# A reordering of the attention stage and of the hand-over to the experts, in a fused attention and expert kernel

**Trace summary.** How to read it: one execution, slowest core, us unless ns; L and a number is a source line. 1 busy time by engine, 2 the same in 40 slices (tenths; PEclk the granted TensorE clock), 3 DMA queues, 4 the chain that set the end, 5 groups by cost and what they waited for, 6 DMA issues and landing times.

```text
span 363.6 us, 8196 instructions
## 1 busy us (share of the span) xinstructions
PE 343.1 (94%) x2463; PEld 319.5 (88%) x2464; DVE 252.2 (69%) x657; ACT 217.3 (60%) x438; POOL 169.0 (46%) x216
## 2 busy tenths in 40 slices
PE   7899999999989989999989999999999999999970
PEld 7798778778869689999988999999999999999960
DVE  4565788869799868979966665666656665567850
ACT  1432557456425557999387678667866686655450
POOL 3490611655817327178665424532454235424751
PEclk9999999999999999999999999999999999999996
DMA  8963354443523463173253233312331233112210
GB/s 279 387 202 108 102 188 163 130 131 153 183 86 111 136 194 105 47 206 61 47 119 60 16 58 58 48 16 50 58 53 16 42 44 41 30 17 31 29 14 0
DMA packets 25820, 34.70 MB, mean 95 GB/s; under 512 B 2976, under 2 KB 22336, under 8 KB 25792
## 3 DMA queue, kind: packets, MB, share of 16 engines
q0 software_dynamic: 7664, 12.67, 17.3%
q1 hardware_dynamic: 13776, 17.48, 15.2%
q10 hardware_dynamic: 4352, 4.20, 3.9%
HBM read 22.17 MB, written 12.56 MB: 96 GB/s over the span
## 4 chain that ended last, share of the span: by engine, by line
PE 76%; DMA 6%; DVE 5%; POOL 4%; issue 4%; ACT 1%; SPq 1%; DVEq 0%; ACTq 0%; POOLq 0%
PE banks L1421 8%; PE banks L1402 8%; PE banks L1420 8%; PE banks L1422 8%; PE banks L1403 8%; PE banks L1404 8%; PE banks L1230 8%; PE banks L1205 3%; PE banks L1253 3%; PE banks L1378 2%; PE banks L1399 2%; PE banks L1400 2%; DMA row_shift<-in_L_ffn_b 2%; POOL rows_by_expert L418 1%; DMA ctx_ring<-in_ctx 1%
## 5 line engine op out<-in xcount | busy, mean ns | idle before, releaser
L1420 PE MATMUL banks<-w2hi,hidden_hi 128*128 x280 | 78.9, 282 | 0.5 <-DVE hidden_lo L992 0.3
L1421 PE MATMUL banks<-w2lo,hidden_hi 128*128 x280 | 79.1, 283 | 0.0
L1422 PE MATMUL banks<-w2hi,hidden_lo 128*128 x280 | 79.1, 282 | 0.0
L1402 PE MATMUL banks<-xhat_hi,w1hi 128*128 128x256 f32 x256 | 73.8, 288 | 2.2 <-DVE rank L858 1.3
L992 DVE TENSOR_TENSOR hidden_lo<-hidden,hidden_hi 128x512 fp32r<-128x512 f32 (+1 forms) x76 | 48.6, 653 | 39.0 <-ACT hidden_hi L610 39.0
L1403 PE MATMUL banks<-xhat_lo,w1hi 128*128 128x256 f32 x256 | 72.4, 283 | 0.0
L1404 PE MATMUL banks<-xhat_hi,w1lo 128*128 128x256 f32 x256 | 72.4, 283 | 0.0
L455 POOL TENSOR_TENSOR y_gated<-y_shifted,gates_tile 128x256 f32<-128x256 f32 x35 | 31.9, 911 | 78.6 <-DVE y_shifted L1014 76.5
L464 POOL DMA_INDIRECT out<-y_gated,tokens_tile x35 | 57.4, 1641 | 15.7 <-issue 15.7
L623 ACT ACTIVATE hidden<-banks,b_tile 128x256 f32<-128x256 f32 x128 | 53.3, 467 | 17.1 <-PE banks L1404 16.7
L1420 PEld LDWEIGHTS banks<-w2hi,hidden_hi 128*128 128x128 f32 x280 | 53.2, 190 | 1.0 <-issue 1.0
(11 more groups left out here) (218 smaller groups left out, 646.1 us busy)
## 6 DMA issues: line engine op xcount, KB each, us to landing
rows_in<-rows_by_expert SPq DMA_DIRECT2D x16, 261.0 KB, 3.7
w1raw<-in_L_ffn_w POOLq DMA_DIRECT2D x4, 1024.0 KB, 6.6
w_stage<-in_L_ffn_w ACTq DMA_DIRECT2D x16, 256.0 KB, 3.0
x_ring<-in_x SPq DMA_DIRECT2D x4, 512.0 KB, 5.4
ctx_ring<-in_ctx SPq DMA_DIRECT2D x4, 512.0 KB, 4.7
residual_ring<-in_x SPq DMA_DIRECT2D x4, 512.0 KB, 7.9
out<-residual_ring SPq DMA_DIRECT2D x4, 512.0 KB, 2.6
rows_by_expert<-blank_row SPq DMA_DIRECT2D x6, 261.0 KB, 4.7
```

What stands on the lines that cost most here:

```text
L1402: mm(dst, w1hi[:, r, c, w], xhi[:, r, c, :], start=(c == 0), stop=False)
L1420: mm(dst, hh, whi, start=(h == 0), stop=False)
L1421: mm(dst, hh, wlo, start=False, stop=False)
L1422: last = mm(dst, hl, whi, start=False, stop=(h == HC - 1))
```

**Starting point.**

- time, median of 3 runs: 365.07 us (364.99 to 365.44)
- the profiled execution: 365.66 us, span 363.6 us
- granted TensorE clock, mean: 0.99 of full speed
- busy: PE, DVE, ACT, POOL: 343.1, 252.2, 217.3, 169.0 us

**Computes.**

```python
def xattn(queries, keys, values, wq, wk, wv, wo):      # 16 heads of 16 features, on layernorm(x), ctx, ctx
    Q, K, V = heads(queries @ wq), heads(keys @ wk), heads(values @ wv)
    corr = irfft(rfft(Q) * conj(rfft(K)), n=512)       # over the tokens
    top_vals, top_idx = top_k(corr, 6)
    w = softmax(top_vals)
    out = sum(w[..., i, None] * roll_of(V, top_idx[..., i] % 16) for i in range(6))
    return merge(out) @ wo

def ffn(x, w1, b1, w2, b2, wr, br):
    topk_vals, topk_idx = top_k(x @ wr + br, 2)
    gates = softmax(topk_vals)
    h = gelu(einsum('nd,edh->enh', x, w1) + b1[:, None, :])
    y = einsum('enh,ehd->end', h, w2) + b2[:, None, :]
    c = einsum('eh,ehd->ed', gelu(b1), w2) + b2
    return einsum('nk,nkd->nd', gates, y[topk_idx] - c[topk_idx] + c.sum(axis=0))

x = x + xattn(layernorm(x), ctx, ctx, wq, wk, wv, wo)
x = x + ffn(layernorm(x), w1, b1, w2, b2, wr, br)
```

**Patch.** No operation of the computation is added or removed; orders, buffers and waits change.

- K of batch 0 is projected before x of batch 0 is transformed.
- `ctx_wo` of a batch runs in the batch before (that of batch 0 ahead of the first `inverse`). The transposed mixing matrix gets another bank.
- The transposed rows of batches 0 to 2 are kept in the buffer of folded x and no longer in that of the correlation.
- The norm of x of batches 0 and 1 is shared by VectorE and ScalarE, ctx of batch 1 is folded by VectorE, ctx of batch 3 earlier by GpSimd; x and ctx of batches 2 and 3 are loaded and normed earlier.
- In VectorE's program `add_att` stands ahead of `route`; in the last batch `stats_x1` stands behind `row_shift_first`. ScalarE's order follows.
- b2, which `row_shift_first` needs, is loaded ahead of tile 0.
- Parts of `unmoved` (gelu(b1) times w2) move in TensorE's program.

```diff
@@ -214,6 +217,15 @@
 
         def log_bank(b):
             return LOGL if b == B - 1 else LOG
+
+        def mix_bank(b):
+            return INV + 1 if b == B - 1 else QEV
+
+        def k_turn(b, eo):
+            return 4 * b + (1 + eo if b == 0 else 1 + 2 * eo)
+
+        def q_turn(b, eo):
+            return 4 * b + (3 + eo if b == 0 else 2 + 2 * eo)
 
         s_cst, s_wqk, s_wvo, s_wr, s_b1, s_b2, s_w1 = [sem(n) for n in
             ("rest_of_constants_in", "wq_wk_in", "wv_wo_in", "wr_br_in", "b1_in", "b2_in", "w1_in")]
...
@@ -328,23 +342,23 @@
                 n = len(slots(t))
                 sp.dma_start(xg[:, r, 0:n, :], rows[bass.ds(a, n * P), :].rearrange("(s p) c -> p s c", p=P)).then_inc(s_xg[r], 16)
 
+            load_x(3)
+            load_ctx(2)
+            load_ctx(3)
             for b in range(B - 1):
-                if b + 2 < B:
-                    load_x(b + 2)
-                    load_ctx(b + 2)
                 x1_out(b)
                 if b + 2 < B:
                     load_residual(b + 2)
+            sp.wait_ge(s_fc, B)
+            sp.wait_ge(s_inv, 2 * B)
+            sp.wait_ge(s_corr, 2 * B)
+            sp.wait_ge(s_cwo, 2 * B)
+            sp.dma_start(kb[:, :, :], b2.partition_broadcast(P)).then_inc(s_b2, 16)
             sp.wait_ge(s_table, 1)
             for r in range(2):
                 sp.wait_ge(s_scat[r], 16 * 2 * NI * (NEB // 2))
-            sp.wait_ge(s_fc, B)
-            sp.wait_ge(s_inv, 2 * B)
-            sp.wait_ge(s_corr, 2 * B)
             load_tile(0, 0, 0, True)
             load_tile(1, 1, 0, True)
-            sp.wait_ge(s_cwo, 2 * B)
-            sp.dma_start(kb[:, :, :], b2.partition_broadcast(P)).then_inc(s_b2, 16)
             x1_out(B - 1)
             load_tile(2, 0, 1)
             load_tile(3, 1, 1)
...
@@ -425,22 +441,23 @@
             rsqrt(0, mv, vare, rstd, nmr, s_mv, s_rstd, s_xn)
             load_w1(0)
             rsqrt(1, mv, vare, rstd, nmr, s_mv, s_rstd, s_xn)
-            fold_ctx(1)
             load_w1(1)
             step(nc.gpsimd.memset(blank[:, :, :], 0.0))
             nc.gpsimd.memset(blank[:, :, D:D + 1].bitcast(I32), NOBODY).then_inc(s_blank, 1)
             nc.gpsimd.memset(sofar[:, 0, :], 0.0).then_inc(s_blank, 1)
             pool.wait_ge(s_cst, 16)
             cross_spectrum(0)
+            rsqrt(2, mv, vare, rstd, nmr, s_mv, s_rstd, s_xn)
             for b in range(B):
                 if b + 1 < B:
                     cross_spectrum(b + 1)
+                if b == 0:
+                    rsqrt(3, mv, vare, rstd, nmr, s_mv, s_rstd, s_xn)
                 if b + 2 < B:
-                    rsqrt(b + 2, mv, vare, rstd, nmr, s_mv, s_rstd, s_xn)
-                    if b + 2 != 2:
-                        fold_ctx(b + 2)
                     load_w1(b + 2)
                 rsqrt(b, mv2, vare2, rstd2, nmr2, s_mv2, s_rstd2, s_xhat)
+                if b == 0:
+                    fold_ctx(3)
                 if b:
                     scatter(b - 1)
 
...
                 act.wait_ge(ready, b + 1)
-                for i in range(NI):
+                for i in blocks:
                     last = nc_act(dst[:, i, 0:D], src[:, i, :], ACT.Identity, bias=m[:, i, :], scale=r[:, i, :])
                 last.then_inc(done, 1)
 
             def norm_x(b):
-                normed(b, xn[:, b % 2, :, :], xn[:, b % 2, :, :], rstd, nmr, s_rstd, s_xn)
+                blocks, done = {0: (range(2, NI), s_half), 1: (range(0, 2), s_xn)}.get(b, (range(NI), s_xn))
+                normed(b, xn[:, b % 2, :, :], xn[:, b % 2, :, :], rstd, nmr, s_rstd, done, blocks)
 
             def from_bank(use, dst):
                 act.wait_ge(s_dfull, use + 1)
...
@@ -555,7 +573,7 @@
 
             def copy_mix(b):
                 act.wait_ge(s_mt, b + 1)
-                nc_act(mixt[:, :, :], ps[:, INV, 0:D], ACT.Copy).then_inc(s_mtc, 1)
+                nc_act(mixt[:, :, :], ps[:, mix_bank(b), 0:D], ACT.Copy).then_inc(s_mtc, 1)
...
@@ -630,49 +648,48 @@
                     split_x(t + 1, 1 - r)
                 gelus(t, r)
 
+            norm_x(0)
             front(0, 0)
             load_w2(0)
+            copy_k(0)
             front(0, 1)
             norm_x(1)
-            copy_k(0)
             front(1, 0)
             front(1, 1)
             act.wait_ge(s_b1x, 1)
             nc_act(b1t[:, :, :], ps[:, INV + 1, 0:E * HC], ACT.Copy).then_inc(s_b1t, 1)
+            copy_ctx_wo(0)
             evens_copy(0)
             exp_top(0)
+            norm_x(2)
             for b in range(B):
                 if b + 1 < B:
                     copy_k(b + 1)
-                if b == B - 1:
+                if b:
                     copy_xhat(b - 1)
-                    split_w2(4 * b)
-                    copy_ctx_wo(b)
+                split_w2(4 * b)
+                if b == 0:
+                    act.wait_ge(s_b1t, 1)
+                    nc_act(gam[:, :], b1t[:, :, :], ACT.Gelu).then_inc(s_gam, 1)
+                    act.wait_ge(s_gam, 1)
+                    nc_act(gamhi[:, :], gam[:, :], ACT.Copy).then_inc(s_gamhi, 1)
+                copy_value_wo(b, (0,))
+                copy_mix(b)
+                copy_value_wo(b, (1,))
+                if b + 1 < B:
+                    copy_ctx_wo(b + 1)
+                else:
                     act.wait_ge(s_w1, 16 * E)
                     act.wait_ge(s_table, 1)
                     act.wait_ge(s_kq, 4 * B)
                     act.wait_ge(s_prod, 2 * B)
                     split_w1(0, 0, True)
-                else:
-                    split_w2(4 * b)
-                if 0 < b < B - 1:
-                    copy_xhat(b - 1)
+                split_w2(4 * b + 1)
                 if b == 0:
-                    act.wait_ge(s_b1t, 1)
-                    nc_act(gam[:, :], b1t[:, :, :], ACT.Gelu).then_inc(s_gam, 1)
-                    act.wait_ge(s_gam, 1)
-                    nc_act(gamhi[:, :], gam[:, :], ACT.Copy).then_inc(s_gamhi, 1)
-                if b < B - 1:
-                    copy_ctx_wo(b)
-                split_w2(4 * b + 1)
-                copy_value_wo(b, (0,))
-                copy_mix(b)
-                copy_value_wo(b, (1,))
-                if b + 2 < B:
-                    norm_x(b + 2)
+                    norm_x(3)
+                if b:
+                    exp_gap(b - 1)
                 split_w2(4 * b + 2)
-                if b:
-                    exp_gap(b - 1)
                 if b + 2 < B:
                     evens_copy(b + 1, (0,))
                     front(b + 2, 0)
...
@@ -777,8 +796,6 @@
                     v.tensor_tensor(prods[:, eo, 2:4, :], q, ks[:, eo, ::-1, :], ALU.mult).then_inc(s_prod, 1)
 
             def top_lags(b):
-                if b >= 2:
-                    dve.wait_ge(s_log, b - 1)
                 for c in range(DC):
...
@@ -1094,14 +1111,21 @@
             stats_x(0)
             fold_ctx_early(0)
 
-            dve.wait_ge(s_rstd, 1)
-            for i in range(NI):
-                last = v.tensor_scalar(xn[:, 0, i, :], xn[:, 0, i, :], mv[:, i, 0:1], rstd[:, i, :], ALU.subtract, ALU.mult)
-            last.then_inc(s_xn, 1)
+            def norm_half(b, blocks, done):
+                dve.wait_ge(s_rstd, b + 1)
+                for i in blocks:
+                    last = v.tensor_scalar(xn[:, b, i, :], xn[:, b, i, :], mv[:, i, 0:1], rstd[:, i, :],
+                                           ALU.subtract, ALU.mult)
+                last.then_inc(done, 1)
+
+            norm_half(0, range(0, 2), s_xn)
             fold_x(0)
             stats_x(1)
+            fold_ctx_early(1)
+            norm_half(1, range(2, NI), s_half)
             fold_x(1)
             products(0)
+            stats_x(2)
             dve.wait_ge(s_blank, 2)
             dve.wait_ge(s_wr, 32)
             dve.wait_ge(s_cst, 16)
...
@@ -1109,16 +1133,17 @@
             for b in range(B):
                 if b + 1 < B:
                     products(b + 1)
+                split_w2(4 * b)
                 if b == B - 1:
                     first_table()
-                split_w2(4 * b)
-                if b + 2 < B:
-                    stats_x(b + 2)
+                if b == 0:
+                    stats_x(3)
                 if b:
                     choose(b - 1)
                 if b == 0:
                     fold_ctx_early(2)
-                split_w2(4 * b + 1)
+                if b < B - 1:
+                    split_w2(4 * b + 1)
                 if b + 2 < B:
                     fold_x(b + 2)
                 if b == 0:
@@ -1126,16 +1151,17 @@
                     v.tensor_tensor(gamlo[:, :], gam[:, :], gamhi[:, :].bitcast(F32), ALU.subtract).then_inc(s_gamlo, 1)
                 if b == B - 1:
                     split_w1(0, 0)
+                    split_w2(4 * b + 1)
                     add_att(b)
-                    stats_x1(b)
                     take_in(0, 0, 0, True)
                     split_x(0, 0)
                     row_shift_first()
```

(130 more changed lines are left out.)

4 lines of the change are left out of this document (2 added, 2 removed).

**Forecast.** TensorE was taken to bound the attention stage; the 2.1 us gain would be spent in front of tile 0, then the second tile would lose about 1 us, giving 366.0 us, range 363.2 to 367.8.

**Effect.** Slower: a run takes 1.8% more time than it did.

| | before | after |
|---|---|---|
| time, median | 365.11 us (364.99 to 365.44, 4 runs) | 371.62 us (370.72 to 373.35, 4 runs) |
| the profiled execution | 365.66 us, span 363.6 us | 373.35 us, span 371.2 us |
| last matmul ends at | 352.39 us | 358.83 us |

The changed kernel is slower: ratio 1.0185, 95% interval 1.0161 to 1.0209, or 6.5 us by the medians. The profiled execution of after is the slowest of its four, so what its trace shows (6.44 us at the last matmul, 1.25 us more behind it) is a little more than the medians do.

What follows compares the result with a forecast made beforehand.

Steps and rivals of the forecast that it cites:

- The head gains 0.5 us.: Start, batch 0: projecting K between its transforms fills a 1.68 us gap, but Q's projection waits for copied spectra; 0.5 us counted.
- The other two waits that were to go, 0.52 and 1.06 us: TensorE, attention stage: waits for folded context of batch 3 and prefix of batch 1 vanish; with the start, 2.1 us gained.
- Ctx times wo of batch 3, ahead of the attention product of batch 2, makes that product end 1.4 us later.: End of attention stage: a 3.46 us group stands ahead, less 2.1 us gained, so the product ends 1.4 us later.
- The rank of batch 2, for which TensorE waits in tile 0, comes near 133.5 us, where it was, so that up to there the gain is merely spent.: Tile 0: lags start some 3 us later, row shift loses its 2.25 us wait, rank stays near 133.5 us.
- The statistics of batch 3 behind the row shift make the gelus late and cost about 1 us at the second tile.: Expert stage: statistics about 3.8 us later, 2.32 us slack, gelus 1.5 us later; TensorE's second tile waits about 1 us.
- A loss at the second tile, and nothing further.: Expert stage: the wait of about 1 us at TensorE's second tile is the last loss named before the 366.0 us forecast.
- A wait costs its length.: Whole kernel, unstated: removable TensorE waits entered as 1.68, 0.52 and 1.06 us, with no term for the clock.
- The rivals.: Attention into expert stage: VectorE and scatters keep ahead of TensorE, 2.1 us stay won, 363.0 us; chance of faster 0.28.

**Why the time rose, and why the prediction missed its size.**

**The cause.** In the attention stage TensorE looks like the bound, with hardly a gap, but at its end it is not: VectorE's row of work, with ScalarE and GpSimd in between, sets when the expert stage can go on. That row runs from the attention product of batch 2 over its statistics, the lags of batch 3, the first table, the choice of batch 2 and the splits of w2 and w1 (their parts in the split format) to the split rows of tile 0, the first tile of the expert stage, and to the rank of batch 2 (the places of its rows), for which TensorE stops once more inside tile 0. In the changed kernel it begins 1.7 us later (the product ends at 106.57 us, before at 104.86; 0.64 us of this is a late first transform, which no other trace with this start shows) and is 1.2 us longer, so the first expert tile starts at 133.57 us instead of 130.63. The rank comes at 135.75 us instead of 133.43, and TensorE goes on behind it at 135.95 us instead of 133.65. What TensorE had won earlier is waited away in pieces, and two stretches at half clock stand behind them.

By the trace 2.9 us more waiting and 2 x 1.7 us of half clock make 6.3 of the 6.44 us by which the last matmul ends later. By place, TensorE is 2.3 us behind at the rank, 3.1 at tile 1 (half clock), 4.3 at tile 3 (late gelus), 5.75 at tile 5 (a wait of 2.26 us instead of 0.81) and 7.2 at tile 6 (half clock); 0.8 us come back behind it, where a wait of 0.83 us for a split of w1 is gone.

That the row counts was shown by shortening it: with four of VectorE's splits of w2 cut to a column (about 2.4 us less) the stretch from the attention product to the first tile was 1.9 us shorter, TensorE went on behind the rank at 133.39 us, both stretches at half clock were gone from the trace, and the time fell from 371.62 to 369.0 us. This is 2.6 of the 6.5 us. TensorE's own order counts beside it, but only together with the rest. With the orders of VectorE and ScalarE put back the kernel took 369.95 us; with a group of gelu(b1) times w2 moved ahead of a wait of 3.8 us as well, 370.38, as another wait of 3.3 us opened; with ctx times wo of batch 3 put back in place of that, 369.62; with both, 367.45. By the traces the group, where it stood before, filled TensorE's time while VectorE's row ran.

**Point by point.**

- *The head gains 0.5 us.* It gained nothing. From the first transform to the end of the projections of batch 0 both kernels take 14.2 us: one wait of 1.7 us was exchanged for two for copied spectra, 0.78 and 0.69 us. The other two waits that were to go, 0.52 and 1.06 us, did go. That TensorE could still come 1.04 us earlier to the prefix of batch 1 (seen in the kernel of 367.45 us), as a head of 0.5 and a wait of 0.52 us would have it, is luck: the other half came in small pieces elsewhere.
- *Ctx times wo of batch 3, ahead of the attention product of batch 2, makes that product end 1.4 us later.* Right in kind: 1.71 us in this trace, 1.0 to 1.3 us in three others that keep this order (both kernels with filling matmuls and the one with short splits). But it was no loss to be had back alone: with this group alone put back the kernel took 373.45 us, as TensorE then waited 1.67 us for the choice of batch 1 and a stretch at half clock followed.
- *The rank of batch 2, for which TensorE waits in tile 0, comes near 133.5 us, where it was, so that up to there the gain is merely spent.* This step failed. That TensorE depends on the rank there was right, but the rank came at 135.75 us, 2.3 us later. The lags of batch 3 began 3.5 us later (some 3 were expected), the wait of 2.25 us for b2 went as expected, but VectorE waited longer for ScalarE in the row: 1.11 us for a split of w2, now ahead of the first table, 0.95 for one of w1 and 0.39 for the rows of tile 0, 2.45 us in all, where before its waits there, b2 aside, were 1.05 us. These hand-overs between VectorE and ScalarE were left out of the sum. On TensorE the transposes of batch 2, moved ahead of 24 matmuls, waited 1.72 us for rows being normed; TensorE waited again behind them, so this did not set the start of tile 0.
- *The statistics of batch 3 behind the row shift make the gelus late and cost about 1 us at the second tile.* Right in kind and size: from tile 1 to tile 3 TensorE fell 1.2 us further behind, and with the old orders of VectorE and ScalarE it did not there. The statistics themselves came 6.2 us later, not 3.8, since the row ahead of them was late already.
- *A loss at the second tile, and nothing further.* The sum ended too soon. The rows of tile 5 were waited for 2.26 us instead of 0.81, and the second stretch at half clock followed. That the late routing of the last batches makes the rows of tile 5 late fits the order of the work; no run separates it.
- *A wait costs its length.* This was never said, but all terms were priced so, and two stretches at half clock lost 3.4 us of matmul time. In the trace of the kernel before no wait was followed by such a stretch, so no row warned of it.

**The rivals.** Undoing the orders of VectorE and ScalarE took off 1.7 us, that and the group of ctx times wo 2.0 us, and both with the swap on TensorE 4.2 us (367.45 us). The last 2.5 us by medians (367.45 over 364.91 of the kernel before beside it) belong to what was left of the change: the order at the start, the earlier loads and folds, the earlier b2, and on TensorE the earlier ctx times wo of batches 0 to 2, the `logits` behind the first half of `value_wo`, and the prefix of batch 2 behind the attention product of batch 3. In its trace TensorE came 1.04 us earlier to a choice of VectorE's that came no earlier, waited 1.94 us instead of 1.06, and ran the next matmuls at half clock; a second stretch at half clock stood behind a wait of 1.8 us for tile 5. So the early gain was not kept there. Which of these parts makes the 2.5 us was not tried. It is not the clock, as six of this kernel's nine executions had the clock of the kernel before and took 2.4 us more by their median.

**What stays open.** The price of a stretch at half clock was not isolated by an edit. Filling the waits with 15 useless matmuls took away one of the two stretches and moved the other, and the time stayed at 371.75 us; where tile 0 ran at full clock, TensorE waited 0.68 us for the rank instead, so part of the stretch there lay in time that would have been waited. The nine executions just named give an estimate: the three at the lower clock took 1.9 us more by their medians, for two stretches that lose 3.4 us of matmul time in the trace. The kernel with the four short splits still takes 3.7 us more than before; the late statistics explain some 1.7 us of it in the trace, for the rest no run stands.

**What to carry to other kernels.**

An engine that is busy without a gap is the bound only up to the next hand-over: before pricing a saving there, follow the row of the engine that hands over, and with it each wait on a third engine inside the row. Time saved ahead of a row that has not become shorter comes back as idle time, and here stretches at half clock stood behind it. When one engine's order is undone and the same wait shows up at another place, look for the row behind it, and for the work that used to fill the wait: two moves that gained 0.3 us and nothing alone took off 2.5 us together. And look at every execution's clock before a trace is taken for the median: here the trace of the fastest variant showed two stretches at half clock, and six of its nine executions had the higher mean clock of a kernel without them.

**What the runs showed of the hardware.**

- Behind single waits of 1.67, 1.81, 1.93, 1.94, 2.26, 3.29 and 3.77 us, in six kernels, the granted clock went to 0.5 (1.2 GHz) for about 3.4 us, beginning when matmuls were running again, up to 2 us after the wait (102.2 us: wait over; 103 us: half clock). The same came behind smaller waits: 0.68, 0.31 and 1.31 us between 126.7 and 133.6 us in the changed kernel.
- The length of the wait does not settle it. No such stretch stood behind single waits of 1.68 us in the kernel before, 1.72 us in the changed kernel and 1.92 us with the orders of VectorE and ScalarE put back. Waits of 1.33, 0.69, 0.55 and 0.28 us around tile 0 to tile 2 were followed by a stretch with ctx times wo of batch 3 put back (148 us), and 1.33, 0.70, 0.58 and 0.28 us with the four short splits were not. Of nine executions of one kernel three had the lower mean clock (0.979 to 0.980), six did not (0.986 to 0.991).
- The four matmuls of 512 columns behind a wait of 1.94 us took 3.64 us instead of 1.96.
- Some small operations of VectorE took longer while GpSimd worked elementwise on the cross spectrum (99.5 to 103.8 us): in the kernel with ctx times wo of batch 3 and the orders of VectorE and ScalarE put back, four sums of the chosen experts took 1.71 us at 100.47 us and a split of w2 2.27 us at 102.10 us; in the changed kernel, when GpSimd stood idle, 0.75 us at 126.56 us and 0.68 us at 130.54 us. Others in the same stretch did not (a comparison of 0.26 us at 99.96 us), and no run isolates the cause.
